# Second attention: turned maxima in one transfer, q and k in three parts, x turned later

**Profiler page.** The page is one execution under the profiler, slowest core; times in us unless marked ns, Lnnn a source line. Parts: engine busy times, 40 slices in busy tenths (PEclk is TensorE's granted clock), DMA queues, the critical chain, the costliest instruction groups (busy, mean ns, idle before and its releaser), DMA issues. The chain is left out here.

```text
span 1654.3 us, 39967 instructions
## 1 busy us (share of the span) xinstructions
PE 1447.1 (87%) x12956; PEld 1213.5 (73%) x12956; DVE 1086.5 (66%) x2511; ACT 830.5 (50%) x1599; POOL 929.5 (56%) x1170
## 2 busy tenths in 40 slices
PE   4599999999769898898896599999999999999990
PEld 3477777777635455555554499999999999999990
DVE  3376676766557688787874567576675666756754
ACT  2244444444415455565564356555565555655545
POOL 4234434444210233233233598989989989889980
PEclk8799999999959899999998799999999999999995
DMA  6255665665923645444541567667566575665545
GB/s 167 64 132 136 144 156 125 156 139 129 208 55 88 181 133 137 121 134 114 132 124 53 187 203 234 211 202 238 182 230 214 195 240 188 219 225 178 191 115 210
DMA packets 190409, 268.30 MB, mean 162 GB/s; under 512 B 36016, under 2 KB 164224, under 8 KB 175360
## 3 DMA queue, kind: packets, MB, share of 16 engines
q1 hardware_dynamic: 174192, 246.23, 50.0%
q0 software_dynamic: 14304, 18.75, 5.5%
q10 hardware_dynamic: 1840, 2.41, 0.6%
HBM read 188.70 MB, written 52.65 MB: 146 GB/s over the span
## 5 line engine op out<-in xcount | busy, mean ns | idle before, releaser
L1399 DVE TENSOR_REDUCE c_nm<-c_sm 128x1 f32<-128x333 f32 x512 | 237.0, 487 | 53.2 <-PE c_sm L1143 51.8
L1927 POOL TENSOR_TENSOR e_wd<-wd_raw,e_wd 128x512 fp32r<-128x512 f32 x156 | 243.6, 1562 | 12.7
L1872 DVE TENSOR_TENSOR e_h<-e_u,e_silu 128x512 f32<-128x512 f32 x156 | 106.3, 682 | 204.0 <-PE e_u L1782 203.8
L1852 DVE TENSOR_TENSOR gu_lo<-gu_raw,gu_hi 128x1024 fp32r<-128x1024 f32 x156 | 194.7, 1249 | 33.6 <-ACT gu_hi L1810 33.6
L1329 ACT ACTIVATE c_pm<-c_st 128x512 f32<-128x512 f32 x256 | 138.7, 593 | 128.5 <-PE c_st L1156 128.3
L1810 ACT CAST gu_hi<-gu_raw 128x1024 fp32r<-128x1024 f32 x156 | 163.3, 1048 | 77.3 <-PE e_u L1782 50.5
L1143 PE MATMUL c_sm<-ks,qs 96*128 96x333 bf16 x512 | 162.4, 329 | 27.2 <-DMA ks<-scratch_k 11.5
L1913 POOL DMA_INDIRECT scratch_sum<-e_y,e_home x78 | 156.9, 2011 | 41.2 <-issue 25.7
L1780 PE MATMUL e_g<-e_x_hi,gu_hi 128*128 128x256 f32 x624 | 175.3, 281 | 4.4 <-DVE e_h L1872 3.0
L1795 PE MATMUL e_y<-e_wd,e_h_hi 128*128 128x256 f32 x624 | 178.9, 287 | 0.0
L1797 PE MATMUL e_y<-e_wd,e_h_lo 128*128 128x256 f32 x624 | 176.4, 283 | 0.0
(11 more groups left out here) (208 smaller groups left out, 4087.3 us busy)
## 6 DMA issues: line engine op xcount, KB each, us to landing
gu_raw<-in_wg SPq DMA_DIRECT2D x39, 1024.0 KB, 6.8
gu_raw<-in_wu SPq DMA_DIRECT2D x39, 1024.0 KB, 9.4
wd_raw<-in_wd SPq DMA_DIRECT2D x39, 1024.0 KB, 4.7
qs<-b_own SPq DMA_DIRECT2D x192, 64.0 KB, 2.5
ks<-b_own SPq DMA_DIRECT2D x192, 64.0 KB, 2.8
e_xs<-scratch_xs SPq DMA_DIRECT2D x39, 260.0 KB, 8.2
ks<-scratch_k SPq DMA_DIRECT2D x32, 249.8 KB, 4.4
scratch_q<-b_planes SPq DMA_DIRECT2D x16, 384.0 KB, 2.9
```

The costliest lines, as they stand in the source:

```text
L1399: nc.vector.reduce_max(nm[:, st.par, n // TT, n % TT:n % TT + 1], sm_bank[n % sms][:, 0:NK], AX.X, negate=True).then_inc(sm_drained, 1)
L1852: nc.vector.tensor_tensor(gu_lo[:, :, :, cut], gu_raw[:, st.par, :, :, cut], gu_hi[:, :, :, cut], ALU.subtract).then_inc(gu_split, 1)
L1927: nc.gpsimd.tensor_tensor(wd[:, st.par, cut, 1], wd_raw[:, cut], wd[:, st.par, cut, 0], ALU.subtract).then_inc(wd_split, 1)
```

**Starting point.**

- median of 3 runs: 1655.88 us (1654.93 to 1657.29)
- the profiled execution, time and span: 1656.08 us, 1654.3 us
- busy share of the span: TensorE, VectorE, ScalarE, GpSimd: 87%, 66%, 50%, 56%
- mean granted TensorE clock: 0.949
- second attention, us of the span: about 500 to 915

**Reference program.**

```python
x = layernorm(x + attn(x))                 # 16 heads of 16, band of 8 on either side

q, k, v = split(x @ w_qkv.T)               # the second attention: 16 heads of 16
k = concatenate([context_k, k]); v = concatenate([context_v, v])     # 77 + 256 keys
a = softmax((q * scale) @ k.T)
x = layernorm(x + (a @ v) @ w_proj.T + b_proj)

logits = x @ router_w.T + router_b         # top 2 of 8 experts, gates by softmax
x = layernorm(x + sum(gate * down(silu(gate_proj(x)) * up(x))))
```

**Change tried.** The three transfers of the turned maxima, one per plane, become one transfer of 48 rows, in both attentions. The second half of the heads of q and k in the second attention is loaded in two parts of four heads; the first of them is issued once the scores of heads 8 to 11 are through, ahead of the maxima, and the last one behind the maxima. The transposition of x (`turn_x`) goes from ahead of the second unit's value products to behind them. The counts that the semaphores are waited for follow.

```diff
+PARTS = ((0, 8), (8, 12), (12, 16))
...
-def load_qk(sp, hbm, kept, cross, s, par, half):
-
-    hs = slice(half * H // HALVES, (half + 1) * H // HALVES)
-    which, keys = ("2", NK) if cross else ("1", N)
-    for name, dst, n in (("q", kept["qs"], N), ("k", kept["ks"], keys)):
-        view, row = hbm[name + which].rearrange("s l (d h) t -> s (l d) h t", h=H), 0
+def load_qk(sp, hbm, kept, s, par, part):
+
+    lo_head, hi_head = PARTS[part]
+    hs = slice(lo_head, hi_head)
+    for name, dst, n in (("q", kept["qs"], N), ("k", kept["ks"], NK)):
+        view, row = hbm[name + "2"].rearrange("s l (d h) t -> s (l d) h t", h=H), 0
         for lo, hi in PLANES[name]:
...
             def load_maxima(st):

                 sp.wait_ge(nm_drained, st.s + 1)
-                for pl in range(3):
-                    sp.dma_start(qs[ROWS + pl:ROWS + pl + 1, st.par], nmT[pl * H:pl * H + H, st.par]
-                                 ).then_inc(nm_loaded[st.par], 16)
+                sp.dma_start(qs[ROWS:ROWS + 3, st.par], nmT[:, st.par]).then_inc(nm_loaded[st.par], 16)
...
-                        load_qk(sp, hbm, kept, True, st.s + 2 - B, st.par, half)
+                        for part in ((0,), (1, 2))[half]:
+                            load_qk(sp, hbm, kept, st.s + 2 - B, st.par, part)
...
             def step(st):

-                for half in range(HALVES):
+                for part, (_, heads) in enumerate(PARTS):
+                    if part == 2 and st.before(B - 1):
+                        load_maxima(Step(st.s + 1, 1 - st.par, st.half + st.par, st.low + 1, st.high + 1))
                     if st.before(B - 2):

-                        sp.wait_ge(tl_filled, st.s * (H // 2) + (half + 1) * (H // 2 // HALVES))
-                        load_qk(sp, hbm, kept, True, st.s + 2, st.par, half)
-                    if half == 0:
+                        sp.wait_ge(tl_filled, st.s * (H // 2) + heads // 2)
+                        load_qk(sp, hbm, kept, st.s + 2, st.par, part)
+                    if part == 0:
                         tail(store_x, st)
-                        if st.before(B - 1):
-                            load_maxima(Step(st.s + 1, 1 - st.par, st.half + st.par, st.low + 1, st.high + 1))
...
-                if h % (H // HALVES) == 0 and t == 0:
-                    pe.wait_ge(qk_loaded[st.par][h // (H // HALVES)], (st.half + 1) * 6 * 16)
+                for part, (heads, _) in enumerate(PARTS):
+                    if h == heads and t == 0:
+                        pe.wait_ge(qk_loaded[st.par][part], (st.half + 1) * 6 * 16)
...
                     if pair == 5:
+                        weigh_between(st, 1)
                         tail(turn_x, st)
-                        weigh_between(st, 1)
```

More of the change, by code:

```diff
@@ L133, in load_qk @@
                          view[bass.ds(s, 1), lo * D:hi * D, hs].rearrange("a p h t -> p (a h) t")
-                         ).then_inc(kept["qk_loaded" + which][par][half], 16)
+                         ).then_inc(kept["qk_loaded2"][par][part], 16)
             row += (hi - lo) * D
@@ L441, in scores @@
                 if h == 0:
-                    pe.wait_ge(nm_loaded[st.par], st.half * 48 + 48)
+                    pe.wait_ge(nm_loaded[st.par], st.half * 16 + 16)
                 if st.since(1) or h >= 2:
@@ L648, in drain_maxima @@
                 if st.since(2):
-                    act.wait_ge(nm_loaded[st.par], st.half * 48)
+                    act.wait_ge(nm_loaded[st.par], st.half * 16)
                 nc.scalar.copy(nmT[:, st.par], a_bank[0:3 * H, 0:N // 2].bitcast(bf16)).then_inc(nm_drained, 1)
@@ L2086, in program @@
         kept.update(routed)
-        for which in "12":
+        for which, parts in (("1", HALVES), ("2", len(PARTS))):
             kept["qk_loaded" + which] = [[ctx.enter_context(nc.semaphore(f"qk{which}_loaded{a}{b}"))
-                                          for b in range(HALVES)] for a in range(2)]
-            kept["rest_loaded" + which] = [ctx.enter_context(nc.semaphore(f"rest{which}_loaded{a}")) for a in range(2)]
+                                          for b in range(parts)] for a in range(2)]
+        kept["rest_loaded2"] = [ctx.enter_context(nc.semaphore(f"rest2_loaded{a}")) for a in range(2)]
         first_attention(nc, hbm, kept)
```

**Estimate beforehand.** TensorE's fixed order was taken to set the second attention's pace. Savings of 12, 6 and 9 us make 27, less 9 for VectorE: 1655.9 - 18, about 1638 us, range 1626 to 1651.

**Effect.** Faster: a run takes 1.2% less time than it did.

The changed kernel takes 1633.10 us (median of 4 runs, 1630.85 to 1635.12) against 1655.41 us before; the ratio is 0.9878, with a 95% interval of 0.9847 to 0.9909.

The account below looks back on a forecast made before the run.

Parts of the forecast that it names:

- the way in which the maxima pay: Second attention: one issue lets the turned maxima land about 1.2 us earlier, against a mean wait of 1.1; 12 us back.
- the worth of the split: Second attention, keys: first quarter behind the half arrives a step's tail earlier, last is needed later; 9 of 11.5 us go.
- The clock: Second attention: half speed just behind a wait for the maxima; shorter waits may give some back, not counted.
- The turned x: Second attention: 9.4 of 14.2 us of waits go, ScalarE's copy before pair 6's exponentials returns some; 6 us counted.
- VectorE's share: Second attention: some of the 27 us saved turns into waits for VectorE's banks; a third left there, 9 us.
- The strongest way to the other side: Heads 8 to 11's transfers delay second-attention maxima 1 us in 14 steps, x's copy delays exponentials: 1662 us; slower 0.08.

Follow-up runs that it names:

- the three parts alone: Kernel before, with the second half of q and k loaded in two parts and the maxima, still three transfers, issued between them; 1655.85 us, ratio 1.0011.
- four parts: Whole change, with the first half of q and k also split, heads 0 to 3 loaded once their scores are through; 1630.67 us, ratio 0.9846.

**Why the total was right and its parts were not.**

The prediction, 1638 us with a range of 1626 to 1651, held: 1633.10 us measured, a gain of 22 us where 18 were forecast. Two of its steps failed: the way in which the maxima pay, and the worth of the split. That the sum came out near is partly luck: the 9 us counted for the split and the 9 us taken off again for VectorE cancel, the maxima gained 10 of their 12 us mostly by ways that were not counted, and 5 us that the split adds in company have no explanation.

**The main cause: the single transfer of the maxima.** With it alone, in both attentions, the kernel took 1642.92 us, a ratio of 0.9938 or 10 us, about half of the gain. The prediction counted 12 us for it, by one way alone: it held that one issue of a third of 1.78 us would let the rows land 1.2 us earlier, and so end nearly all of TensorE's wait for them in the second attention. This step failed. The issue is 0.77 us long, 1.0 us shorter than the three, but from the end of ScalarE's copy of the maxima to the first scores it is still 2.9 us instead of 3.2, and the wait went from 14.9 to 10.8 us: 4 us instead of 12. The three transfers had overlapped, each landing 1.8 us (median) after its own issue; merging them takes away issue time and little of the landing. The Trainium skill ("DMA: Bandwidth & Descriptors", section "Anatomy of one DMA — SWDGE (gpsimd) path") puts the fixed part of a transfer that GpSimd issues at about 2.0 us whatever its size; the 1.8 us of an 8 KB transfer issued by SyncE here is of that order.

The rest came by two ways that the prediction did not count, and some of it probably in the first attention (below). They are read from single profiled executions, so their sizes need not add up to the 10 us of the medians.

- The 1.0 us of issue time: the transfers behind the maxima in SyncE's queue start that much earlier. It shows where the next k was late, in the third of the kernel's 16 steps (one sequence each), with 3 MB of expert weights ahead of it: the weights were issued 1.2 us earlier behind the copy, and the wait for k fell from 3.63 to 1.99 us. That the one follows from the other fits the order of the queue, but was not isolated. With the clock, steps three and four went from 57.2 to 51.4 us (56.3 and 56.7 in the two other profiles with three transfers, 52.1 to 52.9 in the three with one transfer and x later). In the later steps the earlier k was worth nothing, as with the split below; a step that ran at full clock throughout went from 24.85 to 24.48 us, most of it the 0.3 us of the landing.
- The clock, which the prediction named and put at nothing. In the third step TensorE's clock fell to half speed while it waited for k or up to 1.5 us behind that. Over steps three and four the mean clock was 0.88 with the wait of 3.63 us and 0.97 with 1.99; where only 0.45 us of it was left (first half of q and k split too) it stayed at 1.00, and the two steps took 46.7 us. The Trainium skill ("TensorE: Matmul & The Clock Gate", section "What's actually happening") says that activity releases the throttle; the three mean clocks, higher the less TensorE had waited, agree. The waits for the maxima go the same way. In the three profiles with three transfers they were 1.0 to 1.4 us in steps five to fourteen, and in six of these thirty steps a half-speed stretch began within 1 us behind them (25.6 to 26.5 us a step); in the four with one transfer and the first half of q and k whole they were below 0.9 us, and none of the forty steps has a stretch there.

**The split of q and k: counted at 9 us, worth nothing alone.** With the three parts alone the kernel took 1655.85 us, a ratio of 1.0011 (0.9987 to 1.0035). This is the step that failed clearly. The trace named the transfer of k as releaser of 11.5 us of waits, and these waits did go, down to 3.3; but the next score product then waited 0.53 us for VectorE to read its bank where its predecessor had waited 0.49 us for k, started as late in the step as before (9.54 and 9.53 us), and the step stayed at 24.85 us. The single transfer removes the same wait for k by itself (2.0 us were left of 11.5). In company with the two other parts the split lowered the median by 5 us (1639.82 without it, 1634.78 with it, on the same chip); why is not shown.

**The turned x: counted at 6 us, measured at 6.** Alone it took 1650.58 us, a ratio of 0.9965. The size was right, the reason for its cut was not: the prediction let ScalarE's copy delay the exponentials, but TensorE's wait for ScalarE's exponentials stayed at 0.6 us in all. TensorE had waited 0.66 us per step for x, and a step at full clock became 0.41 us shorter; what took the difference was a new wait of 0.74 us for the first heads of k of the sequence after the next. With the first half of q and k split as well, this wait vanished and the full-clock step fell from 24.1 or 24.2 to 23.50 us.

**VectorE's share: a third of everything, 9 us.** A share for VectorE was right, its spread was not. It swallowed one part whole, the wait for k just ahead of its own, and let the others through: TensorE waited 5.8 us for it before, 11.4 with the split alone, 10.5 with the whole change.

The strongest way to the other side, that the parts issued ahead of the maxima delay them, did not come about: with the whole change it is under 3.1 us from the end of the copy to the first scores in all steps that ran at full clock, and 3.2 us before. It did come about when the first half of q and k was split as well: in two steps SyncE was still issuing k when the copy ended, and the first scores came 0.8 and 1.5 us later.

The prediction left out the first attention, where the transfer of the maxima changed in the same way. The stage of the second attention begins at 486.7 to 491.7 us in the five profiles with one transfer (mean 488.9) and at 490.0 to 495.5 in the three with three (mean 492.5). Some 3 us of the single transfer's gain are likely to come from there, but this was not isolated.

**What to carry to other kernels.**

Where a trace names the last releaser of a wait, ask what the engine would wait for next: a wait for k of 0.49 us was worth nothing, since the product behind it then waited 0.53 us for VectorE. Merging small transfers on one queue gains little landing (0.3 us here) and the issue time of all but one (1.0 us); the issue time pays only where a later transfer is waited for and nothing else is as late. When a wait in the middle of a fixed order goes, look for the data that is needed next: it has lost the same slack. And each transfer put ahead of an urgent one in a queue costs its issue time when it comes late: with four parts the maxima were twice issued 0.7 and 1.6 us later.

**What the runs showed of the hardware.**

One transfer of 48 rows took 0.77 us to issue, three of 16 rows 1.78 us together; but the first reader started 2.1 us after the single issue had ended (732.50 + 0.77 to 735.37) and 1.4 us after the last of the three (745.76 + 1.78 to 748.96).

How long TensorE ran at half speed went with how long it had waited. Over steps three and four of the second attention the mean clock was 0.88 in the three profiles where the third step's wait for k was 3.3 to 4.6 us, 0.93 or 0.94 where it was 2.2 to 2.9, 0.97 where it was 1.99 and 1.00 where it was 0.45. Half-speed stretches in later steps came and went between executions of the same kernel: one execution of the whole change had a step of 26.84 us at a clock of 0.81, and in the other no step from the fifth to the fourteenth was over 24.55 us.
